# Four chained layers on one core: shared gate and up weights issued by GpSimd, a bias loaded as a row, fillers of 512 columns

**Profiler page.** How to read it: one execution, slowest core, us unless ns; L and a number is a source line. 1 busy time by engine, 2 the same in 40 slices (tenths; PEclk the granted TensorE clock), 3 DMA queues, 4 the chain that set the end, 5 groups by cost and what they waited for, 6 DMA issues and landing times.

```text
span 66.0 us, 1123 instructions
## 1 busy us (share of the span) xinstructions
PE 61.6 (93%) x315; PEld 52.1 (79%) x315; DVE 48.0 (73%) x97; ACT 37.7 (57%) x73; POOL 25.5 (39%) x28
## 2 busy tenths in 40 slices
PE   5989999999999999999999999999999999999900
PEld 5979888888888888888888888888888888899800
DVE  0162376887698685599999979899899855975920
ACT  0374266699987883997777665445664466080000
POOL 4010369378758568857755920000025000004000
PEclk9999999999999999999999999999999999999999
DMA  0597999999999200000000000000000000000242
GB/s 0 83 270 224 366 358 346 312 305 289 228 364 353 86 8 0 0 10 0 0 0 0 0 0 0 0 10 0 0 0 0 0 0 0 0 0 0 89 153 86
DMA packets 8709, 6.50 MB, mean 98 GB/s; under 512 B 1408, under 2 KB 7168, under 8 KB 8704
## 3 DMA queue, kind: packets, MB, share of 16 engines
q1 hardware_dynamic: 7840, 6.03, 31.1%
q10 hardware_dynamic: 864, 0.40, 2.1%
HBM read 5.91 MB, written 0.52 MB: 97 GB/s over the span
## 4 chain that ended last, share of the span: by engine, by line
PE 84%; DMA 6%; DVE 4%; issue 1%; DVEq 0%
PE up_ps L646 8%; PE up_ps L652 8%; PE gate_ps L649 8%; PE up_ps L649 8%; PE gate_ps L652 8%; PE gate_ps L646 8%; PE acc_ps L665 7%; PE acc_ps L663 7%; PE acc_ps L662 7%; DMA b_nat<-in_L_cond_Bs 6%; DVE out_sb L519 2%; PE gate_ps L716 2%; PE gate_ps L583 2%; DVE x2T L564 1%; PE up_ps L600 1%; PE up_ps L697 1%
## 5 line engine op out<-in xcount | busy, mean ns | idle before, releaser
L288 POOL TENSOR_TENSOR w_lo<-w_raw,w_hi 128x512 fp32r<-128x512 f32 x15 | 19.4, 1294 | 11.0 <-ACT w_hi L350 7.8
L377 ACT ACTIVATE gelu_g<-gate_ps 128x512 f32<-128x512 f32 x24 | 14.3, 599 | 15.1 <-PE gate_ps L652 14.4
L513 DVE TENSOR_TENSOR h_lo<-up_ps,h_hi 128x512 fp32r<-128x512 f32 x23 | 15.7, 681 | 0.2
L505 DVE SCALAR_TENSOR_TENSOR up_ps<-up_ps,route_w,gelu_g 128x512 f32<-128x512 f32 x15 | 11.4, 757 | 5.5 <-PE up_ps L652 5.2
L370 ACT ACTIVATE h_hi<-up_ps 128x512 fp32r<-128x512 f32 x23 | 13.7, 594 | 0.6 <-DVE up_ps L503 0.6
L646 PE MATMUL up_ps<-x_hi,w_hi 128*128 128x512 f32 x24 | 9.3, 393 | 0.0
L652 PE MATMUL up_ps<-x_lo,w_hi 128*128 128x512 f32 x24 | 9.2, 390 | 0.0
L649 PE MATMUL gate_ps<-x_hi,w_lo 128*128 128x512 f32 x24 | 9.2, 390 | 0.0
L649 PE MATMUL up_ps<-x_hi,w_lo 128*128 128x512 f32 x24 | 9.2, 389 | 0.0
L652 PE MATMUL gate_ps<-x_lo,w_hi 128*128 128x512 f32 x22 | 8.6, 390 | 0.0
L646 PE MATMUL gate_ps<-x_hi,w_hi 128*128 128x512 f32 x22 | 8.6, 389 | 0.0
(11 more groups left out here) (116 smaller groups left out, 82.5 us busy)
## 6 DMA issues: line engine op xcount, KB each, us to landing
w_raw<-in_L_cond_skill_gate SPq DMA_DIRECT2D x4, 256.0 KB, 4.2
w_raw<-in_L_cond_skill_up SPq DMA_DIRECT2D x4, 256.0 KB, 5.1
w_raw<-in_L_cond_skill_down SPq DMA_DIRECT2D x4, 256.0 KB, 5.4
gw<-in_L_cond_weight SPq DMA_DIRECT2D x2, 512.0 KB, 6.2
x_nat<-in_x SPq DMA_DIRECT2D x2, 256.0 KB, 4.6
w_raw<-in_L_cond_shared_gate SPq DMA_DIRECT2D x1, 256.0 KB, 4.7
w_raw<-in_L_cond_shared_up SPq DMA_DIRECT2D x1, 256.0 KB, 4.9
w_raw<-in_L_cond_shared_down SPq DMA_DIRECT2D x1, 256.0 KB, 5.2
```

What stands on the lines that cost most here:

```text
L288: nc.gpsimd.tensor_tensor(w_lo[:, ws, m], w_raw[:, ws, m], w_hi[:, ws, m].bitcast(F32), ALU.subtract).then_inc(w_lo_ready, 1)
L377: nc.scalar.activation(gelu_g[:, s % GELUS], gate_ps[s % GATES][:], ACT.Gelu_apprx_tanh) \
L505: nc.vector.scalar_tensor_tensor(up[:], up[:], route_w[:, b, k - 1:k], gelu_g[:, s % GELUS], ALU.mult, ALU.mult).then_inc(h_ready, 1)
L513: nc.vector.tensor_tensor(h_lo[:, s % H_SLOTS], up_ps[s % UPS][:], h_hi[:, s % H_SLOTS].bitcast(F32), ALU.subtract).then_inc(h_lo_ready, 1)
```

**Timings so far.**

- time, median of 3 runs: 66.93 us (66.82 to 66.94)
- profiled execution: its own time: 67.8 us
- profiled execution: span: 66.0 us
- PE busy: 61.6 us (93%)
- DVE busy: 48.0 us (73%)
- ACT busy: 37.7 us (57%)
- POOL busy: 25.5 us (39%)
- granted TensorE clock: 1.0

**Computes.**

```
# x: (2, 512, 128), cond: (2, 8); all float32
x = x + x @ W_base.T + b_base + 2 * sum_e cond[b, e] * (x @ As[e].T) @ Bs[e].T          # layer 0
# layer 1: the two experts with the largest cond, weighted, and a shared one
x = x + sum_k w[b, k] * mlp(x, skill[sel[b, k]]) + mlp(x, shared)                       # H=128, I=512
#   mlp(x, g, u, d) = (gelu_tanh(x @ g) * (x @ u)) @ d
x = x + x @ (mask2 * sum_g cond[b, g] * weight2[g]).T + bias2                           # layer 2
x = x + x @ (mask3 * sum_g cond[b, g] * weight3[g]).T + bias3                           # layer 3
```

**Modification.** SyncE no longer issues the shared gate and up weights; GpSimd does, right after it has built the identity. The bias of layer 0 is loaded as one row of 128 numbers on one partition instead of one number on each of 128 partitions; TensorE turns it into a column with a product of one column, and ScalarE copies it from PSUM. The product stands where a filler of 256 columns stood. Every `keep_busy` product is up to 512 columns wide instead of 128, for the same number of columns in all.

```diff
         w0_lo = sb("w0_lo", [P, P], F32R)
+        bias0_row = sb("bias0_row", [1, P])
         bias0 = sb("bias0", [P, 1])
...
-        ones_bf16 = nc.const_aps.tensor(1.0, (P, P), BF16)
+        ones_bf16 = nc.const_aps.tensor(1.0, (P, T), BF16)
...
+        bias0_ps = acc_ps[0][:, T // 2:T // 2 + 1]
...
             sp.dma_start(x_nat[:, 0], x_v[0]).then_inc(x_in[0], 16)
-            sp.dma_start(w_raw[:, 0, 0], shared_gate).then_inc(w_in[0][0], 16)
-            sp.dma_start(w_raw[:, 0, 1], shared_up).then_inc(w_in[0][1], 16)
...
                                     pattern=[[-1, P]], channel_multiplier=1).then_inc(ident_ready, 1)
+
+            pool.dma_start(w_raw[:, 0, 0], shared_gate).then_inc(w_in[0][0], 16)
+            pool.dma_start(w_raw[:, 0, 1], shared_up).then_inc(w_in[0][1], 16)
...
-            act.dma_start(bias0[:], b_base.rearrange("(p a) -> p a", a=1)).then_inc(bias0_in, 16)
+            act.dma_start(bias0_row[:], b_base.rearrange("(a p) -> a p", a=1)).then_inc(bias0_in, 16)
...
             def x1_upper(b):
-                act.wait_ge(bias0_in, 16)
+                act.wait_ge(bias0_ready, 1)
...
+            act.wait_ge(bias0_ps_ready, 1)
+            nc.scalar.activation(bias0[:], bias0_ps, ACT.Copy).then_inc(bias0_ready, 1)
             x1_upper(0)
...
                 ts = x1_columns(b, half)
-                dve.wait_ge(bias0_in, 16)
+                dve.wait_ge(bias0_ready, 1)
...
             def keep_busy(columns):
-                for first in range(0, columns, P):
-                    n = min(P, columns - first)
-                    mm(busy_ps[:, 0:n], ones_bf16, ones_bf16[:, 0:n], start=True, stop=True)
+                for first in range(0, columns, T):
+                    n = min(T, columns - first)
+                    mm(busy_ps[:, 0:n], ones_bf16[:, 0:P], ones_bf16[:, 0:n], start=True, stop=True)
...
                     pe.wait_ge(xT_ready, half + 1)
+                    if half == 1:
+
+                        pe.wait_ge(bias0_ready, 1)
...
             layer0_base(1)
-            keep_busy(2 * P)
+
+            pe.wait_ge(bias0_in, 16)
+            mm(bias0_ps, bias0_row[:], ident[0:1, 0:1], start=True, stop=True).then_inc(bias0_ps_ready, 1)
             layer0_row0()
```

More of the change, by code:

```diff
@@ L155, in cond_resid_kernel @@
         bias0_in = sem("bias0_in")
+        bias0_ps_ready = sem("bias0_ps_ready")
+        bias0_ready = sem("bias0_ready")
         w_in = [[sem(f"w_in{s}_{m}") for m in range(3)] for s in range(NSETS)]
```

**Predicted.** The prediction took the chain from b_nat through TensorE's transposes, w0_eff and x1_hi into the first gate product as the bound. Crowding +0.4 and better rate -0.2 gave +0.2 us: 67.1 us, range 66.4 to 67.7.

**Outcome.** New time over old: 0.994, so faster.

The changed kernel takes 66.81 us (median of 20 runs) against 67.20 us for the kernel before (median of 20); the ratio is 0.994, with a 95% interval of 0.992 to 0.996. It is faster by about 0.4 us.

A forecast was written before the change was run, and what follows sets the result against it.

The forecast's parts named there:

- the first gate product: End of the bounding chain; TensorE is nearly full behind it, so a delay here moves the end one for one.
- the wide fillers: TensorE's fillers, 512 columns wide, end a little earlier, which was said to gain nothing.
- Crowding by GpSimd's loads: At the start, 32 to 96 KB moving ahead of b_nat's last packets costs 0.2 to 0.6 us, taken as +0.4.
- Early TensorE work at a better rate for a later start: A chain starting 0.4 us later has more of its TensorE work at the better rate: 0.2 us back.
- The way to the other side: Wide fillers speed the four transposes, b_nat uncrowded: 0.6 us saved, 66.3 us; faster by over 0.2% had chance 0.34.
- The bias: Row, one-column matmul and copy fit into TensorE's wait before w0_eff and ScalarE's before x1_hi: 0, at most 0.05 us.

**Why the prediction was wrong.**

The forecast was 0.2 us slower, and the kernel became 0.4 us faster. That 66.81 us still lies between the 66.4 and 67.7 of the forecast is owed to the width of that range and is luck as far as the sum goes, which pointed the other way. Its base was 66.93 us, from three runs; twenty gave 67.20.

**The main cause.** The change is faster mainly because a fetch of TensorE's instructions no longer falls among the last stores, and it moved because TensorE's program became shorter. The traces count 663 TensorE instructions after and 716 before: 27 products and their weight loads fewer (288 products against 315) and one wait more. In the kernel before TensorE fetches a third block of 16 KB of instructions from 62.4 to 63.8 us, among the last stores: the last store's issue takes 1.07 us instead of 0.35, and from that issue to the end of the span it is 2.89 us instead of 2.15. Putting the length back to 716 with waits that do no work, while the whole change stayed, brought the fetch back, made that issue 1.21 us and lost the gain (1.0085 of the kernel before, interval 1.0032 to 1.0137). Taking four wait instructions out of the kernel before, without touching a filler or a load, moved the fetch behind the span and gave 0.9953 (0.9920 to 0.9987); merging two pairs of late fillers, also four instructions, gave 0.9913 (0.9876 to 0.9950). In the nine traces read here the span ends 3.4 to 3.5 us behind the start of the last sum where that packet is among the stores (three traces) and 2.6 us behind it where it is not (six). Length alone is not the rule: two kernels with the bias as a row and narrow fillers have 717 TensorE instructions, one more than before, and no third packet in the span.

The Trainium skill, page "Runtime: NRT & Kernel Launch", section "Instruction fetch mechanics", says that an engine's instructions are refilled in blocks of 16 KiB, 256 instructions, through a DMA queue of the sequencer's own, at a cost that is mostly hidden. The trace agrees on the block (three packets of 0.05 MB in all); on the cost it differs where the fetch meets the last stores, and the measurement decides: 0.74 us in the profiled executions.

**What the prediction left out.** Its sum stopped at the first gate product and took it that a delay or gain there moves the end one for one. For this change that held: the profiled gate product came 0.18 us earlier and the last sum 0.16 us earlier. It does not hold always: in the kernel before with four wait instructions fewer the gate product came 0.39 us earlier and the last sum no earlier. The step that failed is that the sum had no term for the end of the kernel, because no edit was made there, and counted the wide fillers as worth nothing. With fewer filler instructions the end became 0.74 us shorter in the profiled executions. The page of before showed the three instruction packets, and the sum gave them no price.

**Crowding by GpSimd's loads, priced at +0.4 us.** The direction was right and the size too large. VectorE's first use of b_nat began at 4.37 to 4.45 us in four traces with the loads on SyncE and narrow fillers, and at 4.53 and 4.56 us in two with the loads on GpSimd and narrow fillers: 0.1 to 0.2 us. The rest of the 0.34 us by which b_nat landed later in the changed kernel goes, as far as single traces show it, with the wide start fillers, which the prediction did not connect with b_nat: with them alone that use began at 4.62 us (one trace). The two loads moved alone measured 0.9988 (0.9952 to 1.0025).

**Early TensorE work at a better rate for a later start, priced at -0.2 us.** The direction was right and the size too small: the four transposes took 0.59 us of the chain against 1.06, a gain of 0.47 that repaid the late b_nat and left 0.18 at the gate product. The traces with narrow fillers fit the step: transposes that began at 5.17, 5.28 and 5.37 us took 1.07 to 1.11 us in the timeline, those that began at 5.42, 5.46 and 5.52 us took 0.66. These are six executions, and with wide start fillers 0.66 us was measured in three that began at 5.38 us or later, so width and start are not separated. The granted clock reads 1.00, the level of 2.4 GHz, in every stretch shown, also while the fillers needed 3.84 us for 4,480 columns; so the page does not show when the rate rises.

**The way to the other side.** The prediction named an earlier rate behind wide fillers, worth 0.6 us, as the strongest way to a faster kernel. A faster kernel came, but mainly by another way: with the start fillers narrow and the transposes at 1.02 us, merging the late fillers gained as much as the whole change (0.9913 and 0.994).

**The bias, priced at 0.** The step was a little off. The row's two product instructions stand in the chain of the changed kernel with 0.31 us, mostly where TensorE had waited for w0_eff; w0_eff came 0.25 us earlier and x1_hi 0.17, so they cost about 0.08 us (an estimate from one trace of each) where 0.05 was allowed. The bias alone measured 0.9977 (0.9943 to 1.0011).

**What stays open.** The profiles before and after differ by 0.94 us in time, the medians by 0.4. In the runs that count for the ratios the spans of the kernel before ran from 64.9 to 66.0 us, those of the changed kernel from 64.9 to 65.2. So the loss at the end differs from execution to execution, or the early rate does, or both; only the profiled executions can tell, and there is one of each kernel. It is also not shown why the packet holds up the issue on ScalarE's queue. The fetch ends at 63.8 us, and between 64.0 and 64.5 us the store packets of both queues move almost one at a time (a share of 0.05 to 0.06, one engine of 16); this fits stores that queue behind the packet on one DMA engine, but the records do not name the engine, and no run tests it.

Three kernels with narrow start fillers had no third packet in the span and gained less: the whole change with narrow fillers (0.9985), the bias alone (0.9977) and the kernel before with four wait instructions fewer (0.9953). Their spans did fall, by 0.35 to 0.55 us in the median, but the time outside the span rose: it was 1.94 us or more in 26 of the 34 runs that count for their ratios, up to 2.2, where the kernels before and after have 1.72 to 1.83 in every run. With four wait instructions fewer the trace shows the fetch there, 1.1 us behind the end of the span; in the other two no row shows it. Why the kernel with four wait instructions fewer pays for a fetch behind the span and the one with merged late fillers, which also has 712 TensorE instructions, does not (1.74 to 1.82 us) stays open. Whether the wide start fillers add something of their own was not separated: 0.9899 with them and 0.9913 with the merged late fillers overlap.

**What to carry to other kernels.**

Where a kernel ends in stores, look at the packets of the instruction queue in the last microseconds: the number of instructions of an engine whose own work is over can decide what meets the last store. An edit that changes how many instructions an engine issues should be tested against one that changes only the count, for example with repeated waits taken out or put in. Compare the span and the time outside it as well: a fetch that leaves the span can still cost behind it. And a gain in the first microseconds is only believed when the last arithmetic moves by the same amount; the rest of the difference lies behind it.

**What the runs showed of the hardware that was not expected.**

One 16 KB packet of instructions among three stores of 128 KB went with a last store's issue of 1.07 to 1.21 us in all three profiles that have it (before, the loads alone, and the changed kernel with its old length); in the six that lack it and are told of above the issue took 0.35 us. With 716 TensorE instructions the packet was there in all three; with 663, 664, 712 and also 717 it was not. The waits on a semaphore already set, 53 instructions spread over TensorE's steps, cost about 0.1 us in all: the first gate product was 0.14 us earlier than in the changed kernel, the last sum 0.03 us. TensorE's rate in the first 7 us differed between executions with the same start fillers: 0.66 us or 1.00 to 1.06 us of the chain for the same four transposes.
